# The third kernel row of a 3x3 convolution on the four quarters of TensorE's array, two batches at once, and a new order of every engine's steps

## The chip, the core and the metric

The kernel runs as one program on one core of a Trainium2 chip. The metric is the device time of one execution in microseconds (us), lower is better. TensorE is PE in the profile (its weight loads PEld), VectorE DVE, ScalarE ACT, GpSimd POOL, SyncE SP.

## What is computed

The input x is 32 images of 56 x 56 pixels with 64 channels, all float32:

```python
x = x + relu(conv3x3(group_norm(x, 32 groups), k * 1.001 / (abs(k) + 0.001)))
t = x as (32, 3136, 64)
t = t + attention(layer_norm(t))     # 8 heads, keys normalised over the positions, queries over the 8 of a head
t = t + moe(layer_norm(t))           # 8 experts 64 -> 256 -> 64 with gelu, the best two of a token, softmax of two
```

The convolution is "SAME", stride 1, with 64 channels in and 64 out. Every token goes to two of the eight experts.

## The kernel before

**Pairs and turns.** Images are taken two at a time, 16 pairs. There is one loop over 18 turns. A pair enters in turn n and its work is spread over up to three turns: transposes, group norm and convolution in turn n, attention, router logits and gating mainly in turn n+1, sorting of its tokens into blocks by expert pair in turn n+2. From turn 5 on each turn also runs 12 blocks of 512 tokens through two experts. After turn 17 a tail works off the remaining blocks.

**The order of the steps.** The tables `STEPS` and `BLOCK_STEPS` give every step a slot time for each engine that takes part in it. `program(engine)` sorts an engine's steps by slot modulo `SPAN`; only the resulting order matters, since all engines then run freely and wait on semaphores. Every engine works its list strictly in order. Steps that matter here:

- `tx`: transposes of raw pixels into `xpad`. `norm` r: ACT applies the group norm to 14 rows of both images. `cv` b: 7 rows of the convolution for both images, b = 0 to 7 ("batch"); PE fills one PSUM bank, ACT empties it into `conv_y`.
- `yt` b: PE turns the convolution's output to token order, DVE adds it to `x_tok`. `tok`: SP loads `x_tok`. `ln_m`, `ln_x`, `ln_sq`, `ln_v`, `ln_r`, `ln_c`: the parts of a layer norm; its last one, `ln_c`, on DVE makes what PE needs for `k` and `qv` (attention) or `xg` and `lg` (router logits).
- `qn` b: DVE sums queries' exponentials and takes the reciprocal, POOL multiplies; PE's `qb` turns the result, `out` b multiplies it with the context, DVE adds it to `x_tok`.
- `gate_a`, `route_a` to `route_d`, `queue_a`, `queue_b`: DVE work that chooses experts and gives every token its place (`place_at`). `sc` j: POOL scatters 128 rows to their places, 49 of them a turn, in the following turn.
- Blocks: `b_ld` (SP loads), `b_xt`, `b_h0`, `b_h1`, `b_y0`, `b_y1`, `b_yt` (PE, with gelu and evacuation on ACT, and DVE's weighting and sum of the block before in `b_yt`), `b_sc` (POOL scatters the finished block before it, four DMAs).

Four PSUM banks (`BANKS`) serve all `PRE_KINDS` steps in rotation: a step's bank is that of the fourth such step before it.

**The convolution.** `xpad` holds the padded image twice: partitions 64 to 127 hold image row R, partitions 0 to 63 hold row R-1. One matmul over 128 partitions thus applies two kernel rows (taps 0 and 1). The third kernel row (`conv_w` tiles 3 to 5) reads `xpad` one row further down, where the upper half holds the row wanted; the weights of the lower half are zero. The two images go to output partitions 0 to 63 and 64 to 127, so a batch is six pairs of 128-row, 64-column matmuls with 392 elements each.

## Time and profile before

| | us |
|---|---|
| median of three runs | 3167.38 |
| lowest, highest | 3162.68, 3171.23 |
| the profiled execution's own time | 3160.21 |
| its span | 3158.5 |

The span is what the rows below are measured in, from the first to the last instruction. Engines overlap; a busy share is an average over stages with different limits. A float32 matmul leaves two records, so a batch of the convolution is 24 records. A float32 transpose leaves one.

### The profile page before, as it was taken

The numbers are of one execution on the slowest core, as the hardware profiler recorded it, in microseconds if no ns is written. First come the engines' busy times: TensorE is split into PE (matmuls) and PEld (weight loads), VectorE is DVE, ScalarE is ACT, GpSimd is POOL, SyncE is SP. The second block draws the span as 40 slices with busy tenths as digits, with TensorE's granted clock in tenths as the row PEclk, the third lists the DMA queues.
The fourth block names the chain that finished last, engine by engine and source line by source line (L and its number), as shares of the span: only waits on it lengthen the run. The fifth ranks groups of instructions, "written<-read, shape, count | busy, mean of one in ns | idle before, by whom it ended". The sixth has DMA issues, their size and how long they took to land.

```text
span 3158.5 us, 61022 instructions
## 1 busy us (share of the span) xinstructions
PE 2705.0 (86%) x19054; PEld 1449.6 (46%) x19054; DVE 2206.4 (70%) x5060; ACT 1933.9 (61%) x3314; POOL 1880.9 (60%) x1837
## 2 busy tenths in 40 slices
PE   3878696899999999999999989999999977589996
PEld 2545454554545545454545454554545443134332
DVE  3588889887968687877878887869697875123222
ACT  2345352576766666766667676666676656378784
POOL 0015344265766757575757575666767575767777
PEclk8899797999999999999999999999999988799998
DMA  9404224142526152535344343526151413244442
GB/s 228 114 25 115 78 81 135 53 129 87 158 70 171 54 168 63 165 82 154 92 131 117 121 127 91 152 69 170 58 168 48 145 51 92 76 122 131 122 112 55
DMA packets 406799, 345.83 MB, mean 109 GB/s; under 512 B 258189, under 2 KB 347028, under 8 KB 400656
## 3 DMA queue, kind: packets, MB, share of 16 engines
q1 hardware_dynamic: 343632, 260.62, 30.7%
q0 software_dynamic: 53760, 78.84, 7.4%
q10 hardware_dynamic: 9088, 2.47, 0.5%
q8 instruction: 157, 2.57, 0.3%
q14 instruction: 162, 1.33, 0.1%
HBM read 261.66 MB, written 147.47 MB: 130 GB/s over the span
## 4 chain that ended last, share of the span: by engine, by line
PE 31%; DVE 24%; POOL 19%; issue 16%; DMA 4%; SPq 3%; ACT 2%; ACTq 1%; POOLq 0%; DVEq 0%
POOL rows L732 10%; POOL out L738 9%; PE psum L987 7%; PE psum L1079 5%; PE psum L1088 4%; PE psum L1040 2%; PE psum L1056 2%; PE psum L997 2%; DMA x_tok<-in_x 2%; DVE QT L1335 2%; DVE bns L1438 2%; PE psum L1016 1%; PE psum L1047 1%; DVE lnv L1265 1%; DMA out<-o_sb,xb 1%
## 5 line engine op out<-in xcount | busy, mean ns | idle before, releaser
L732 POOL DMA_INDIRECT rows<-R,place_at x784 | 813.6, 1038 | 397.9 <-issue 282.6
L738 POOL DMA_INDIRECT out<-o_sb,xb x624 | 660.0, 1058 | 499.3 <-DVE o_sb L1574 329.0
L987 PE MATMUL psum<-xpad,conv_w 128*64 128x392 f32 x3072 | 532.5, 498 | 21.7 <-ACT xpad L815 20.1
L891 ACT ACTIVATE h_sb<-psum,w2b 128x512 f32<-128x512 f32 x624 | 395.0, 686 | 214.7 <-PE psum L1079 197.0
L1079 PE MATMUL psum<-xts,w1b 64*128 64x512 f32 x1248 | 379.7, 687 | 21.1 <-ACT h_sb L891 19.6
L987 PEld LDWEIGHTS psum<-xpad,conv_w 128*64 128x64 f32 x3072 | 216.8, 136 | 331.2 <-issue 320.7
L1088 PE MATMUL psum<-h_sb,w2b 128*64 128x512 f32 x1248 | 319.5, 618 | 16.1 <-ACT h_sb L891 16.1
L738 POOL DMA_INDIRECT out<-o_sb,xpad x272 | 270.8, 996 | 97.0 <-issue 84.5
L714 POOL TENSOR_TENSOR QT<-QT,q_sum 112x512 f32<-112x512 f32 x112 | 123.4, 1124 | 253.9 <-DVE q_sum L1521 253.0
L1010 PE MATMUL psum<-WT,conv_y 128*112 128x256 f32 x896 | 229.2, 393 | 13.4 <-DVE conv_y L1279 7.8
L974 PE MATMUL psum<-ident,raw 112*128 112x112 f32 x896 | 140.3, 302 | 95.8 <-ACT xpad L840 33.3
L840 ACT COPY xpad<-psum 128x448 f32<-128x448 f32 x224 | 136.4, 652 | 114.7 <-PE psum L974 106.9
L921 ACT ACTIVATE h_sb<-psum,VT 128x512 f32<-128x512 f32 x272 | 164.6, 688 | 65.7 <-PE psum L1142 64.9
L1010 PEld LDWEIGHTS psum<-WT,conv_y 128*112 128x112 f32 x896 | 156.7, 181 | 95.2 <-issue 48.5
L822 ACT COPY VT<-psum 112x256 f32<-112x256 f32 x224 | 80.0, 370 | 184.4 <-PE psum L1010 183.9
L974 PEld LDWEIGHTS psum<-ident,raw 112*128 112x128 f32 x896 | 107.2, 162 | 169.5 <-issue 83.3
L1568 DVE TENSOR_TENSOR y_w<-psum,xb 128x512 f32<-128x512 f32 x156 | 107.3, 688 | 100.6 <-PE psum L1105 98.7
L815 ACT ACTIVATE xpad<-xpad,gn 128x784 f32<-128x784 f32 (+2 forms) x160 | 159.3, 1026 | 19.8 <-DVE gn L1469 18.1
L997 PE MATMUL psum<-ident,conv_y 128*64 128x64 f32 x3136 | 128.5, 244 | 48.1 <-DVE x_tok L1477 47.4
L1265 DVE TENSOR_REDUCE lnv<-ln_sq 128x7 f32<-128x448 f32 x224 | 137.1, 612 | 38.3 <-ACT ln_sq L805 38.1
L997 PEld LDWEIGHTS psum<-ident,conv_y 128*64 128x64 f32 x3136 | 118.2, 157 | 91.9 <-DVE x_tok L1477 51.9
L897 ACT ACTIVATE y_sb<-psum,w1b 128x512 f32<-128x512 f32 x156 | 107.0, 686 | 74.4 <-PE psum L1088 72.5
(230 smaller groups left out, 5178.3 us busy)
## 6 DMA issues: line engine op xcount, KB each, us to landing
rows<-rows SPq DMA_DIRECT2D x236, 264.0 KB, 6.3
xb<-rows SPq DMA_DIRECT2D x156, 264.0 KB, 2.7
x_tok<-in_x SPq DMA_DIRECT2D x16, 1568.0 KB
w2b<-w2x SPq DMA_DIRECT2D x312, 65.0 KB
w1b<-w1x SPq DMA_DIRECT2D x312, 64.2 KB
xpad<-rows SPq DMA_DIRECT2D x68, 264.0 KB, 2.7
raw<-in_x SPq DMA_DIRECT2D x32, 448.0 KB
raw<-in_x SPq DMA_DIRECT2D x32, 440.0 KB
```

Source lines behind the costliest of these rows:

```text
L732: pool.indirect_dma_start(rows[:, :], bass.IndirectOffsetOnAxis(ap=place_at[:, j:j + 1], axis=0), R[:, j, :], None) \
L738: pool.indirect_dma_start(out_rows, bass.IndirectOffsetOnAxis(ap=block_rows[:, t, COL_ID:COL_ID + 1].bitcast(U32), axis=0), tokens[:, t, : ...
L815: ins = act.activation(part, part, ACT.Identity, bias=shift[h, :], scale=scale[h, :])
L891: act.activation(h_sb[:, e, q, :], psum[:, HB0 + e, :], ACT.Gelu, bias=w2b[:, i, e, 2 * C + q:2 * C + q + 1]).then_inc(S["h_ready"], 1)
L921: act.activation(h_sb[:, e, q, :], psum[:, HB0 + 2 * q + e, :], ACT.Gelu, bias=t_w2[:, k % TAIL_RING, e, 2 * C + q:2 * C + q + 1]).then_in ...
L974: ins = pe.transpose(dst[:, TQ * r:TQ * r + TQ], raw[0:TQ, 4 * grp + r, :], ident[0:TQ, 0:TQ])
L987: ins = pe.matmul(dst[64 * i:64 * i + 64, 0:CBL], conv_w[:, t, :], xpad[:, i, r0:r0 + CROWS, dx:dx + HW], start=(t == 0), stop=(t == 5))
L997: ins = pe.matmul(dst[h, C * j:C * j + C], cols[:, JB * b + j, :], ident[:, h], start=True, stop=True)
L1010: ins = pe.matmul(dst[0:LC, 256 * c:256 * c + 256], t[:, o:o + LC], WT4[:, 0:2, :].rearrange("p w m -> p (w m)"), start=True, stop=True)
L1079: ins = pe.matmul(psum[:, HB0 + e, :], w1b[h, i, 128 * q:128 * q + 128], xts[h, i % 2, :], start=True, stop=True)
L1088: ins = pe.matmul(psum[64 * e:64 * e + 64, YB, :], w2b[:, i, e, C * q:C * q + C], h_sb[:, e, q, :], start=(q == 0), stop=(q == 1))
L1265: dve.tensor_reduce(var[:, js], ln_sq[:, :, :], AX.X, ALU.add).then_inc(S["var_dve"], 1)
```

## The change

The first kernel rows stay as they are. The third row is issued once for two batches, after the 128-row matmuls of the second. For the even batch it reads the lower half of `xpad` (partitions 0 to 63, one row further), for the odd batch the upper half, with real weights in both halves of `conv_w` 3 to 5; with two images that is four 64 x 64 quarters, and 12 matmuls instead of 24 zero-padded half ones. An even batch's bank is reported full only then. One more weight load at the start fills the lower half. The tables are replaced; slots alone change, and the number of steps.

```diff
-    ("cv", CONV_BATCHES, 0, dict(
-        pe=(57.29, 62.98, 82.72, 94.73, 103.22, 107.54, 129.95, 137.06,),
-        act=(64.53, 68.79, 87.6, 105.73, 108.1, 114.92, 139.88, 150.85,))),
+    ("cv", CONV_BATCHES, 0, dict(
+        pe=(59.02, 65.13, 82.72, 82.73, 103.22, 103.23, 129.95, 129.96,),
+        act=(68.32, 68.53, 85.92, 89.03, 109.63, 115.18, 139.88, 150.85,))),
...
                 load(conv_raw[h, 0:3, :], conv[i].rearrange("x ci co -> ci x co"))
+                load(conv_raw[h, 3:6, :], conv[2].rearrange("x ci co -> ci x co"))
...
-            load(conv_raw[64:128, 3:6, :], conv[2].rearrange("x ci co -> ci x co"))
...
                     pe.wait_ge(*at("norm_act", n, 1 + last_row // 14))
-                    for t in range(6):
-                        r0, dx = CROWS * b + t // 3, t % 3
+                    for dx in range(3):
                         for i in range(2):
-                            ins = pe.matmul(dst[64 * i:64 * i + 64, 0:CBL], conv_w[:, t, :],
-                                            xpad[:, i, r0:r0 + CROWS, dx:dx + HW], start=(t == 0), stop=(t == 5))
+                            pe.matmul(dst[64 * i:64 * i + 64, 0:CBL], conv_w[:, dx, :],
+                                      xpad[:, i, CROWS * b:CROWS * b + CROWS, dx:dx + HW], start=(dx == 0), stop=False)
+                    if b % 2 == 0:
+                        return
+
+                    for dx in range(3):
+                        for half in range(2):
+                            h = slice(64 * half, 64 * half + 64)
+                            r0 = CROWS * (b - 1 + half) + 2 - half
+                            for i in range(2):
+                                ins = pe.matmul(bank_of(n, name, b - 1 + half)[64 * i:64 * i + 64, 0:CBL], conv_w[h, 3 + dx, :],
+                                                xpad[h, i, r0:r0 + CROWS, dx:dx + HW], start=False, stop=(dx == 2))
+                            if dx == 2 and half == 0:
+                                ins.then_inc(S[f"pre_full{place(n, (name, b - 1))[0]}"], 1)
```

Other steps that move: SP's `tok` goes ahead of the turn's last `b_ld`; DVE's `queue_a` goes ahead of the first three `yt`; PE's `b_h0` of block 6 goes ahead of `m`, and `norm` 2 and `cv` evacuations shift a few places on ACT.

**PE, in a turn with blocks, from `out` 0 on.** Before; L1040 is `out`, L1079 `b_h`, L1088 `b_y`, L1016 `qb`, L987 `cv`:

```order
1238 L1040 MATMUL psum<-Q,ctx_m 128x448 x2
1239 L1079 MATMUL psum<-xts,w1b 128x512 x2
1240 L987 MATMUL psum<-xpad,conv_w 64x392 x12
1241 L1088 MATMUL psum<-h_sb,w2b 64x512 x4
1242 L1040 MATMUL psum<-Q,ctx_m 128x448
1243 L1016 MATMUL psum<-ident,QT 128x112 x4
```

Of the change (L1047 is `out`, L1086 `b_h`, L1095 `b_y`, L982 the first two kernel rows, L992 the third):

```order
1077 L1086 MATMUL psum<-xts,w1b 128x512 x2
1078 L1042 MATMUL psum<-WT,ctx_m 128x128
1079 L1023 MATMUL psum<-ident,QT 128x112 x8
1080 L1047 MATMUL psum<-Q,ctx_m 128x448 x2
1081 L982 MATMUL psum<-xpad,conv_w 64x392 x12
1082 L992 MATMUL psum<-xpad,conv_w 64x392 x12
1083 L1095 MATMUL psum<-h_sb,w2b 64x512 x4
1084 L1047 MATMUL psum<-Q,ctx_m 128x448
```

Batches 2 and 3 now both stand between `out` 1 and `out` 2, where batch 2 alone stood; batch 3 stood before `out` 6.

**DVE, at the start of a turn.** Before, behind `b_yt` 0 (L1477 is `yt`, L1388 to L1400 `queue_a`, L1258 `ln_m`; some rows of `queue_a` lie between):

```order
3138 L1574 TENSOR_TENSOR o_sb<-y_w,xb 128x256
3139 L1477 TENSOR_TENSOR x_tok<-psum,x_tok 128x448 x2
3140 L1388 TENSOR_TENSOR QT<-slot_row,cls 128x56
...
3151 L1400 TENSOR_REDUCE q_col<-QT 128x2x2
3152 L1258 TENSOR_REDUCE lnv<-x_tok 128x7 x2
3153 L1477 TENSOR_TENSOR x_tok<-psum,x_tok 128x448
```

Of the change (L1484 is `yt`, L1395 to L1407 `queue_a`, L1265 `ln_m`):

```order
3877 L1581 TENSOR_TENSOR o_sb<-y_w,xb 128x256
3878 L1395 TENSOR_TENSOR QT<-slot_row,cls 128x56
...
3889 L1407 TENSOR_REDUCE q_col<-QT 128x2x2
3890 L1484 TENSOR_TENSOR x_tok<-psum,x_tok 128x448 x3
3891 L1265 TENSOR_REDUCE lnv<-x_tok 128x7
3892 L1484 TENSOR_TENSOR x_tok<-psum,x_tok 128x448
```

`queue_a` moves ahead of `yt` 0 and 1, and `yt` 2 ahead of the first `ln_m`.

**POOL, from the start of a turn to the first `qn`.** Before (L732 is `sc`, L738 a block's four scatters, L714 `qn`):

```order
134 L732 DMA rows<-R,place_at 121344x132 x2
135 L738 DMA out<-o_sb,xb 100352x64 x4
136 L732 DMA rows<-R,place_at 121344x132 x6
137 L738 DMA out<-o_sb,xb 100352x64 x4
138 L732 DMA rows<-R,place_at 121344x132 x4
139 L738 DMA out<-o_sb,xb 100352x64 x4
140 L732 DMA rows<-R,place_at 121344x132
141 L738 DMA out<-o_sb,xb 100352x64 x4
142 L732 DMA rows<-R,place_at 121344x132 x21
143 L738 DMA out<-o_sb,xb 100352x64 x4
144 L714 TENSOR_TENSOR QT<-QT,q_sum 112x512 x2
```

Of the change (L728 is `sc`, L734 a block's scatters, L710 `qn`):

```order
137 L728 DMA rows<-R,place_at 121344x132 x2
138 L734 DMA out<-o_sb,xb 100352x64 x4
139 L728 DMA rows<-R,place_at 121344x132 x10
140 L734 DMA out<-o_sb,xb 100352x64 x8
141 L728 DMA rows<-R,place_at 121344x132 x2
142 L734 DMA out<-o_sb,xb 100352x64 x4
143 L728 DMA rows<-R,place_at 121344x132 x20
144 L734 DMA out<-o_sb,xb 100352x64 x4
145 L710 TENSOR_TENSOR QT<-QT,q_sum 112x512 x2
```

The number ahead of `qn` is the same, 34 and 20; five of the `sc` are taken earlier, four ahead of `b_sc` 1 and 2 and one ahead of `b_sc` 3, so that 20 instead of 21 stand behind `b_sc` 3.

## Rows read from the trace of the kernel before

**Rows 1.** The page: busy time, share of the span and instructions

```profile
PE 2705.0 (86%) x19054; PEld 1449.6 (46%) x19054; DVE 2206.4 (70%) x5060; ACT 1933.9 (61%) x3314; POOL 1880.9 (60%) x1837
```

**Rows 2.** Busy time by stretch: length, then PE, PEld, DVE, ACT, POOL, clock, DMA

```profile
411.00:545.00 134.00, 102.31 (x860) 66.68 (x859) 115.06 (x272) 58.66 (x107) 56.72 (x58) 0.85 0.29 85
...
1526.00:1696.00 170.00, 156.25 (x1148) 84.64 (x1146) 134.47 (x308) 113.57 (x195) 111.64 (x106) 0.96 0.41 117
```

**Rows 3.** Timeline of POOL: start, length, operation, idle before it and its releaser

```profile
1557.17 2.13 POOL L714 TENSOR_TENSOR QT<-QT,q_sum 112x512 f32<-112x512 f32 x2
...
1686.64 0.99 POOL L738 DMA_INDIRECT out<-o_sb,xb  x1 [1.88 <-DVE o_sb L1574]
...
1726.52 2.12 POOL L714 TENSOR_TENSOR QT<-QT,q_sum 112x512 f32<-112x512 f32 x2
```

**Rows 4.** Timeline of DVE around the first `qn`

```profile
1548.12 0.55 DVE L1521 RECIPROCAL q_sum<-q_sum 112x64 f32<-112x64 f32 x1
```

**Rows 5.** Timeline of PE around the first `qn`

```profile
1534.69 1.13 PE L1079 MATMUL psum<-xts,w1b 64*128 64x512 f32 x4
1535.75 4.17 PE L987 MATMUL psum<-xpad,conv_w 128*64 128x392 f32 x24
...
1546.54 1.15 PE L1031 MATMUL psum<-KT,VT 112*64 112x64 f32 x32
...
1558.42 0.98 PE L1016 MATMUL psum<-ident,QT 112*128 112x112 f32 x4 [5.84 <-POOL QT L714]
```

**Rows 6.** Timeline of PE from `out` 1 to the first `xg`

```profile
1567.82 4.17 PE L987 MATMUL psum<-xpad,conv_w 128*64 128x392 f32 x24
...
1573.64 1.02 PE L1040 MATMUL psum<-Q,ctx_m 128*128 128x448 f32 x2
...
1587.81 8.12 PE L987 MATMUL psum<-xpad,conv_w 128*64 128x392 f32 x48
...
1597.21 1.47 PE L1047 MATMUL psum<-ident,keys 128*128 128x128 f32 x12
```

**Rows 7.** Timeline of DVE over the same stretch

```profile
1571.53 0.67 DVE L1519 TENSOR_REDUCE q_sum<-QT 112x64 f32<-112x512 f32 x1
...
1574.70 0.68 DVE L1551 SCALAR_TENSOR_TENSOR x_tok<-psum,bkr,x_tok 128x448 f32<-128x448 f32 x1 [1.43 <-PE psum L1040]
...
1586.42 0.69 DVE L1551 SCALAR_TENSOR_TENSOR x_tok<-psum,bkr,x_tok 128x448 f32<-128x448 f32 x1 [1.33 <-PE psum L1040]
1588.66 0.62 DVE L1265 TENSOR_REDUCE lnv<-ln_sq 128x7 f32<-128x448 f32 x1 [1.55 <-ACT ln_sq L805]
...
1591.70 0.62 DVE L1265 TENSOR_REDUCE lnv<-ln_sq 128x7 f32<-128x448 f32 x1 [0.70 <-ACT ln_sq L805]
...
1595.36 1.70 DVE L1279 TENSOR_TENSOR keys<-keys,lnv 128x448 f32<-128x448 f32 x3
```

**Rows 8.** Timeline of DVE at the start of a turn

```profile
1647.24 1.15 DVE L1477 TENSOR_TENSOR x_tok<-psum,x_tok 128x448 f32<-128x448 f32 x2 [0.95 <-DMA x_tok<-in_x]
...
1651.30 1.15 DVE L1258 TENSOR_REDUCE lnv<-x_tok 128x7 f32<-128x448 f32 x2
1652.37 0.61 DVE L1477 TENSOR_TENSOR x_tok<-psum,x_tok 128x448 f32<-128x448 f32 x1
```

**Rows 9.** Timeline of PE at the same place

```profile
1653.03 1.76 PE L997 MATMUL psum<-ident,conv_y 128*64 128x64 f32 x28 [3.69 <-DVE x_tok L1477]
```

**Rows 10.** Timeline of PE and of DVE in a turn without blocks, at `out` 2

```profile
441.43 4.17 PE L987 MATMUL psum<-xpad,conv_w 128*64 128x392 f32 x24
...
446.59 0.68 DVE L1551 SCALAR_TENSOR_TENSOR x_tok<-psum,bkr,x_tok 128x448 f32<-128x448 f32 x1 [0.34 <-PE psum L1040]
```

**Rows 11.** Timelines of PE and ACT in the first turn

```profile
69.23 34.48 PE L987 MATMUL psum<-xpad,conv_w 128*64 128x392 f32 x192 [7.51 <-ACT xpad L815]
...
64.98 5.96 ACT L815 ACTIVATE xpad<-xpad,gn 64x784 f32<-64x784 f32 x6 [15.83 <-DVE gn L1469]
...
18.84 0.63 ACTq L766 DMA_DIRECT2D conv_y<-in_L_conv_kernel  x1
```

128 lines of the change are left out of this document (64 added, 64 removed).

## The prediction, as it was put on record

> **What bounds the kernel now.** The page comes first, for the shares: PE is busy 86% of the span, DVE 70%, POOL 60% [rows 1]. Busy time by stretch splits that up. A turn with blocks takes about 170 us and PE works 156.25 of them, DVE 134.47 and POOL 111.64; a turn without blocks takes 134 us, of which DVE works 115.06 and PE 102.31 [rows 2]. So PE looks like the bound of the long turns and DVE of the short ones. That is not enough: four pairs of batches a turn get shorter, and each is worth only what the wait behind it gives back. So I followed one turn round through the timelines.
>
> I start at the first `qn` on POOL, 1557.17 in one turn and 1726.52 in the next, 169.35 apart [rows 3]. The queries' sums were ready at 1548.12 + 0.55 [rows 4], yet POOL multiplied 8.5 us later: it had its scatters to issue first. PE sat idle 5.84 us for it at `qb` 0 [rows 5]. That is stretch C: from `b_sc` 3 at 1686.64, which had waited 1.88 us for DVE's result of a block, to 1726.52, POOL issues 29 scatters back to back, 39.88 / 29 = 1.375 us each [rows 3]. Stretch A runs from `qb` 0 to the logits. PE works without a gap, through `cv` 2, 3, 4, 5, to the first `xg` at 1597.21 [rows 6], but DVE is close behind: its `ln_c` came at 1595.36 [rows 7]. Then DVE gates and routes to the turn's end. Stretch B is the next start of a turn: DVE takes two `yt`, `queue_a`, two `ln_m` and only then `yt` 2 at 1652.37 [rows 8], and PE, which needs that bank, waits 3.69 us, to 1653.03 [rows 9]. From there PE leads to the block that `b_sc` 3 waits for. `cv` 0 and 1 lie ahead of the 5.84 us idle, so a faster PE there waits longer; `cv` 6 and 7 lie under DVE's routing.
>
> **The matmuls.** Two batches in a row take 8.12 us and one 4.17 [rows 6], so 24 records, 12 slots with two records at a time, cost 3.95 us: 0.329 a slot. The third row of two batches is 12 slots now. On four quarters its 24 records need 6: 12 - 6 = 6 slots of 0.329, 1.97 us saved. No row shows four quarters at once. Two column halves run together, as those slots show. Two row halves do too: four records of 64 rows and 512 elements take 1.06 us to the next group's start [rows 5], where two slots of 0.329 x 512 / 392 = 0.430 make 0.86 and four would make 1.72. They write two banks, as the quarters will. I take the product of the two. The 0.20 over 0.86 is what changes of the array's shape cost at both ends, 0.1 each; the pair gets one more. Weight loads don't bind: 32 loads and matmuls of 64 columns and 64 elements took 1.15 us [rows 5], 0.036 each, so 24 need 0.86 us of the 1.97. A pair of batches goes from 8.12 to 8.12 - 1.97 + 0.1 = 6.25 us. Bounds: 6.15, and 8.12 if only two quarters run together.
>
> The Trainium skill (TensorEngine Tiling (Array Packing), Key Properties) says that changing the tiling mode drains the array, which speaks against a third shape inside each pair. It agrees with the trace in that such a change costs something, the 0.20 for two ends; with 0.2 for the one added change instead of 0.1 the sum below moves by 0.1 us a pair, 2 us in all.
>
> **Stretch A.** `out` 2 stood behind `cv` 2 (4.17); now it stands behind 2 and 3 (6.25), 2.1 us later. `b_h0` only changes sides. DVE behind it: `out` 2 to `ln_c` took 1595.36 - 1574.70 = 20.66 us, with waits of 1.33, 1.55 and 0.70 [rows 7], so 17.1 of work. Into that comes `qn` 6 (0.67 and 0.55 [rows 4, 7]), which has moved behind `out` 2: 18.3. `out` 2 is ready 2.1 later, at 1576.8; 1576.8 + 18.3 = 1595.1, and if the 0.70 for ACT stays, 1595.8: where it was. PE gets to `xg` two pairs sooner, 1597.2 - 3.7 = 1593.5, and waits for DVE until about 1596.2. So of 3.7 us saved 1.0 arrives. Bounds: -0.5, if all of DVE's waits stay, to 2.5, if none does.
>
> **Stretch B.** `queue_a` takes 1651.30 - 1648.39 = 2.9 us [rows 8]. `b_yt` 0 ends at 1646.3, just ahead of the 0.95 us wait for `x_tok` [rows 8]. The new order: 1646.3 + 2.9 + 0.6 for `yt` 0 = 1649.8. In the new order on PE, `yt` 3 stands ahead of `tx` 0,1 and 0,2, and needs `yt` 0's bank only. So it starts at 1649.9 instead of 1653.03: 3.1 us. `x_tok` must have landed by 1649.2; it landed at 1647.2, and its load moves ahead of a `b_ld` on SP, so it comes sooner. What is queued behind: that `b_ld` 11 now waits behind `tok`, which waits for the last `rw`; its rows are for a block three later. PE works without large gaps from there to the block of `b_sc` 3, so that comes 3.1 sooner. Bounds: 1, if DVE (full in the same stretch) leads instead, to 4.
>
> **Stretch C.** 28 scatters instead of 29 behind `b_sc` 3: 1.4 us. The four `sc` moved ahead of `b_sc` 1 delay it by 5.5 us; DVE's sum in `b_yt` 3 waits for those rows to be out, and by my reckoning (20 issues from the turn's first `sc`, then 5 us to land) they are, some 4 us ahead.
>
> A turn with blocks: 1.0 + 3.1 + 1.4 = 5.5 us. Stretch A counts in 11 turns (5 to 15), B and C in 12 (5 to 16): 11 x 1.0 + 12 x 4.5 = 65 us.
>
> **Turns 1 to 4.** DVE is the bound. It waited 0.34 us for `out` 2, behind a `cv` of 4.17 [rows 10]. Now it waits 2.1 us longer and has `qn` 6 (1.2) behind that wait instead of ahead: 3.3 us lost, none of it made up. The order of `yt` gives perhaps 1.3 back. Net 2 us slower each, 8 in all; bounds 0 and 14.
>
> **The first turn.** Eight batches take 34.48 us in one go [rows 11]; four pairs save 4 x 1.9 = 7.6. But ACT now has `norm` 2 and 3 behind two evacuations each, and six activations of `norm` take 5.96 us [rows 11], 2.0 for two: about 1 us of wait twice. One more weight load costs 0.63 on ACT's queue [rows 11], and ACT's wait for all of them has moved ahead of its first two evacuations, 1.3. Net 3.7 saved. The tail has no part of the change.
>
> **Sum:** 65 - 8 + 4 = 61 us. Against the profiled execution: 3160.2 - 61 = 3099. That one ran 7 us under the median of three, within 0.3%; the four together centre on 3165, and 3165 - 61 = 3104. I take 3103.
>
> **The rivals.**
> 1. *All that PE saves arrives.* For it: PE's 156 of 170 us. Against it: the idle 5.84 and the DVE chain two microseconds behind PE. Then 4 pairs x 1.87 = 7.5 in 11 turns, and B and C as above: 82 + 54 + 4 = 140, near 3025; half of that, with A at 2.5 and `cv` 6 and 7 counting, is 3075. Chance 0.10.
> 2. *The quarters overlap only in part.* Loads of neighbouring quarters could wait for each other, or only two quarters run at once. Then a pair takes 8.12 again; `out` 2 comes 2 us later still, and DVE has no slack left: A is -1.0, turns 1 to 4 lose 16, the first turn gains none. 54 - 11 - 16 - 4 = 23: 3142. Against it: 24 loads beside 24 matmuls fit without a gap in `cv` today. The Trainium skill (TensorE: Matmul & The Clock Gate, The mechanism) says that weight loads overlap running matmuls only when the row group differs, which would serialise two quarters of a half; the 3.95 us for 24 loads and matmuls on two column halves of all rows disagree with it. Chance 0.13.
> 3. *The new order gives nothing.* B's gain is taken by DVE, which is as full as PE there, and DVE's wait for `out` 2 isn't made up (A -2). 12 x 1.9 - 22 - 8 + 4 = about 0: 3155 to 3172. Chance 0.10.
> 4. *Slower: quarters run one after another.* The third row takes 24 slots, 7.9 us, the pair 3.95 + 7.9 = 11.8. On PE in stretch A that is 7.4 more than before, 3.7 in the other two places partly hidden. 11 x (7.4 + 1.5) - 54 + 4 x 7 + 14 = +86: 3250. It decides from a pair of 9.4 us on, where 3.2 us more than my 6.25 meet 11 turns, 4 short turns and 4 pairs of the first: 19 x 3.2 = 61. Against it: both kinds of halves overlap. Chance 0.07.
>
> **How the numbers follow.** The forecast has 0.60, with its own range 3080 to 3130 from the bounds of A and B. A measurement of this kernel can't tell less than about 0.3%, 10 us, from no change. Faster by more than that: the forecast, rivals 1 and 2, 0.83. Within it: most of rival 3, 0.09. Slower: rival 4 and a little of 3, 0.08. The range, 3050 to 3150, leaves out rivals 3 and 4 and the far half of 1.
>
> **What the profile after would show.** The third row of two batches: 24 records in 2.0 to 2.2 us, two batches together in 6.2. Period of a turn with blocks about 164. DVE's wait for `out` 2 up from 1.43 to 4 or 5 us, the wait of PE for `xg` on DVE up from nothing to 2 or 3. The 3.69 us of `yt` 3 halved or gone. From `b_sc` 3 to `qn` 0 about 38.5 us. PE's idle ahead of `qb` 0 longer, as `cv` 0 and 1 give nothing. Turns 1 to 4 longer by some 2 us. It is wrong if the quarter records start in pairs one slot apart, if `b_sc` 1 holds up DVE's sum, or if the period ends in a wait that I haven't named.

## The result, and the profile after

The changed kernel takes 3135.77 us (median of 4 runs, 3130.79 to 3139.38) where the one before took 3165.03 (3162.66 to 3171.23): ratio 0.9903, 95% interval 0.9881 to 0.9926. It is 29 us faster, about 1%. I had forecast 61, and 3103 us; 3135.77 lies outside the forecast's own range of 3080 to 3130. The profiled execution has a span of 3128.8 us against 3158.5, so the difference of the spans, 29.7 us, can stand for that of the medians. Single parts of a profiled execution are less firm than the sum: a second profile of the same changed kernel (e12 below) has 162.9 instead of 160.3 us in the first of them.

To see where the 30 us of the spans come from, I cut both traces at the first `qn` on POOL of each turn, the mark of the prediction. All times in us:

| | before | after | difference | forecast |
|---|---|---|---|---|
| start to the first `qn` | 166.9 | 160.3 | -6.6 | -3.7 |
| turns 1 to 4 (periods between first `qn`s) | 546.3 | 575.5 | +29.2 | +8 |
| the eleven long periods | 1851.4 | 1805.8 | -45.6 | -60.5 |
| from there to the end | 593.9 | 587.2 | -6.7 | -4.5 |
| span | 3158.5 | 3128.8 | -29.7 | -61 |

Two thirds of the miss, 21 of 31 us, lie in the four short periods, which are the forecast's turns 1 to 4. (I number a turn below by the `qn` that opens its period: turn 1 after the change is the second short period, opened at 299.44, and turn 2 the third, opened at 442.48; in the kernel before, turn 2 is opened at 432.81.) The page's line of shares answers to [rows 1]; PE's work fell by 84 us, DVE's not at all. The number of PE's records is 19054 in both kernels: the third row of two batches takes 12 matmuls, 24 records, before and after. Where "The change" says "12 matmuls instead of 24", it is the time that halved and not the number; four of the new ones run at once where two of the old ones did.

```profile
PE 2621.0 (84%) x19054; PEld 1382.3 (44%) x19054; DVE 2207.4 (71%) x5060; ACT 1934.3 (62%) x3314; POOL 1871.6 (60%) x1837
```

Busy time by stretch, columns as in [rows 2]: first one long period, then turns 1 and 2.

```profile
1559.10:1723.40 164.30, 149.77 (x1142) 79.43 (x1142) 132.36 (x306) 113.97 (x196) 110.34 (x106) 0.97 0.42 121
```
```profile
299.44:442.48 143.04, 101.63 (x856) 66.53 (x852) 116.66 (x271) 57.89 (x106) 57.90 (x57) 0.80 0.27 82
442.48:582.24 139.76, 97.94 (x860) 62.91 (x858) 116.72 (x271) 57.50 (x106) 57.31 (x57) 0.82 0.30 84
```

**A long turn came near its forecast.** The timeline of PE shows `qb` 0, two batches with their third row, the first `xg`, and `yt` 3:

```profile
1560.37 0.57 PE L1023 MATMUL psum<-ident,QT 112*128 112x112 f32 x4 [1.98 <-POOL QT L710]
...
1569.43 4.17 PE L982 MATMUL psum<-xpad,conv_w 128*64 128x392 f32 x24
1573.53 2.21 PE L992 MATMUL psum<-xpad,conv_w 64*64 64x392 f32 x24
...
1598.57 1.70 PE L1054 MATMUL psum<-ident,keys 128*128 128x128 f32 x12 [1.27 <-DVE keys L1286]
...
1652.62 1.03 PE L1004 MATMUL psum<-ident,conv_y 128*64 128x64 f32 x28 [1.20 <-DVE x_tok L1484]
```

The timeline of DVE, at `out` 2 and at `ln_c`, and that of POOL, with `qn` 0, `b_sc` 3 and the next `qn` 0:

```profile
1578.60 0.68 DVE L1558 SCALAR_TENSOR_TENSOR x_tok<-psum,bkr,x_tok 128x448 f32<-128x448 f32 x1 [5.47 <-PE psum L1047]
...
1597.80 1.70 DVE L1286 TENSOR_TENSOR keys<-keys,lnv 128x448 f32<-128x448 f32 x3
```
```profile
1559.12 2.12 POOL L710 TENSOR_TENSOR QT<-QT,q_sum 112x512 f32<-112x512 f32 x2
...
1684.57 0.99 POOL L734 DMA_INDIRECT out<-o_sb,xb  x1 [1.31 <-DVE o_sb L1581]
...
1723.42 2.12 POOL L710 TENSOR_TENSOR QT<-QT,q_sum 112x512 f32<-112x512 f32 x2
```

The third row's 24 records take 2.21 us and the pair 1575.74 - 1569.43 = 6.31 (forecast 6.25). DVE waits 5.47 us for `out` 2, up from 1.43 [rows 7], yet `ln_c` comes 38.7 us behind `qn` 0, against 38.2 before [rows 3, 7]: most of the wait is made up. The marks of the turn, in us behind its `qn` 0:

| | before | after | sooner | forecast |
|---|---|---|---|---|
| `xg` [rows 6] | 40.04 | 39.45 | 0.6 | 1.0 (A) |
| `yt` 3 [rows 9] | 95.86 | 93.50 | 2.4 | 4.1 (A and B) |
| `b_sc` 3 [rows 3] | 129.47 | 125.45 | 4.0 | 4.1 |
| next `qn` 0 [rows 3] | 169.35 | 164.30 | 5.05 | 5.5 (A, B and C) |

The end agrees, the way there less so. At `yt` 3 only 2.4 of the 4.1 us had come. The other 1.7 came between `yt` 3 and `b_sc` 3, where the forecast had nothing. There the kernel before ran at a granted clock of 0.92 and the changed one at 1.00: behind its wait of 3.69 us the 28 records of `yt` 3 took 1.76 us [rows 9], behind the wait of 1.20 they take 1.03. Ten long turns of the kernel before have this wait: where it was 3.40 to 4.03 us (six turns) `yt` 3 takes 1.76, where it was 2.36 (four turns) 1.03. That A and B together gave 4.0 us is in part luck.

One sign went the other way. The forecast had PE's idle time ahead of `qb` 0 longer; it fell from 5.84 [rows 5] to 1.98 us, and in the other long turns from 4.6 to 5.9 before to at most 2.3 after. PE ends its contexts 3.9 us later against `qn` 0: 2.0 of them are there when ACT ends the keys' exponentials, ahead of the pair's second batch, and the rest arises in the pair. In a long turn the idle time hid that delay. A short turn has no such time.

**A short turn lost 6 to 8 us.** In turn 2, these are the timelines of ACT, PE and DVE of the changed kernel from just ahead of `qn` 0 to `ln_c`:

```profile
437.90 3.19 ACT L861 ACTIVATE QT<-QT 112x3584 f32<-112x3584 f32 x1 [2.09 <-DVE QT L1514]
441.14 0.89 ACT L846 ACTIVATE conv_y<-psum 128x392 f32<-128x392 f32 x2
```
```profile
435.06 3.85 PE L982 MATMUL psum<-xpad,conv_w 128*64 128x392 f32 x12 [0.86 <-DVE QT L1503]
438.84 2.21 PE L992 MATMUL psum<-xpad,conv_w 64*64 64x392 f32 x24
441.69 0.65 PE L1030 MATMUL psum<-ident,keys 128*112 128x128 f32 x4 [0.64 <-ACT conv_y L846]
```
```profile
450.83 0.35 DVE L1551 SCALAR_TENSOR_TENSOR ctx_m<-psum,kred,mix_bv 128x128 f32<-128x128 f32 x1 [0.64 <-PE psum L1042]
...
455.56 2.61 DVE L1268 SCALAR_TENSOR_TENSOR keys<-lnv,x_tok 128x448 f32<-128x448 f32 x2
460.31 0.69 DVE L1558 SCALAR_TENSOR_TENSOR x_tok<-psum,bkr,x_tok 128x448 f32<-128x448 f32 x1 [2.13 <-PE psum L1047]
...
478.15 2.23 DVE L1286 TENSOR_TENSOR keys<-keys,lnv 128x448 f32<-128x448 f32 x4
```

The same places in the kernel before, DVE and then ACT:

```profile
439.25 0.35 DVE L1544 SCALAR_TENSOR_TENSOR ctx_m<-psum,kred,mix_bv 128x128 f32<-128x128 f32 x1 [0.64 <-PE psum L1035]
...
462.77 1.70 DVE L1279 TENSOR_TENSOR keys<-keys,lnv 128x448 f32<-128x448 f32 x3
```
```profile
426.04 0.50 ACT L850 ACTIVATE conv_y<-psum 128x392 f32<-128x392 f32 x1
428.23 3.19 ACT L865 ACTIVATE QT<-QT 112x3584 f32<-112x3584 f32 x1 [1.68 <-DVE QT L1507]
```

Read them in order. The mix (the `ctx_m` row) comes 439.25 - 432.81 = 6.4 us behind `qn` 0 before, and 8.4 after: 1.9 us lost ahead of it. From the mix to `out` 2 it is 446.59 - 439.25 = 7.3 us before [rows 10] and 460.31 - 450.83 = 9.5 after: 2.1 lost, as PE has a pair of 6.31 us ahead of `out` 2 and not a batch of 4.17. From `out` 2 to `ln_c` it is 16.2 and 17.8: 1.7 lost, of which `qn` 6, now behind `out` 2, is 1.2. So `ln_c` is 5.7 us late. The two `ln_x` ahead of `out` 2 take 2.61 us where two take 1.2 elsewhere, but that costs nothing here: DVE's wait comes behind them and ends with PE's `out` 2, so with faster ones the wait would be 3.5 and not 2.13 us.

In turn 1 there is another piece. Busy time from `ln_c` to the last logits, in turn 1 and in turn 2, with the granted clock in the third column from the right:

```profile
334.50:349.30 14.80, 14.01 (x142) 11.98 (x144) 5.36 (x14) 8.16 (x22) 0.00 (x0) 0.55 0.01 2
478.10:488.50 10.40, 9.04 (x144) 7.57 (x146) 5.29 (x15) 7.21 (x22) 0.00 (x0) 1.00 0.01 2
```

The same matmuls take 14 us of PE in one and 9 in the other: in turn 1 the stage ran almost wholly at the lower level of TensorE's clock (1.2 GHz), in turn 2 at 2.4. All four short periods, change against before in us, and the granted clock of the stage from `ln_c` to the last logits (before, it is 0.98 to 1.00 in all four):

| period | `qn` 0 to `ln_c` | `ln_c` to last logits | from there to `qn` 0 | sum | clock of the stage |
|---|---|---|---|---|---|
| first | +5.7 | +1.3 | +1.1 | +8.1 | 0.84 |
| second (turn 1) | +5.1 | +4.4 | -1.3 | +8.2 | 0.55 |
| third (turn 2) | +5.7 | +0.1 | +0.4 | +6.1 | 1.00 |
| fourth | +5.6 | +4.5 | -3.3 | +6.8 | 0.55 |

So 22 of the 29 us lie ahead of `ln_c`, in every turn alike. The clock of the logits' stage takes 10 more, of which a part comes back behind it.

How long DVE waited for an output projection in the whole run (total, times, longest), before and after:

```profile
DVE x_tok L1551 <- PE psum L1040: 34.8, 26, 2.0
```
```profile
DVE x_tok L1558 <- PE psum L1047: 74.8, 16, 6.2
```

Only some 10 of the 74.8 us belong to the four short turns (3.60, 2.13, 2.13 and 2.41). The rest lies in the long ones, where most of it is made up.

### The profile page after: what moved, and what is told of

Same layout as the page of the kernel before. It is cut to its first block, busy times and chain, and to the rows that moved or that the text cites. A ratio compares the mean times of both kernels' runs of the same rounds, so it can differ in the third digit from the quotient of the medians.

```text
span 3128.8 us, 61068 instructions
## 1 busy us (share of the span) xinstructions
PE 2621.0 (84%) x19054; PEld 1382.3 (44%) x19054; DVE 2207.4 (71%) x5060; ACT 1934.3 (62%) x3314; POOL 1871.6 (60%) x1837
## 4 chain that ended last, share of the span: by engine, by line
DVE 31%; PE 25%; POOL 18%; issue 16%; ACT 5%; SPq 2%; DMA 1%; ACTq 1%; POOLq 0%; DVEq 0%
POOL out L734 9%; POOL rows L728 9%; PE psum L1086 4%; PE psum L982 3%; PE psum L1095 3%; DVE lnv L1272 2%; PE psum L1063 2%; DVE bns L1445 2%; PE psum L1054 2%; PE psum L992 2%; DVE lnv L1265 2%; DVE QT L1342 2%; DVE y_w L1575 1%; PE psum L1004 1%; ACT ln_sq L801 1%
## 5 line engine op out<-in xcount | busy, mean ns | idle before, releaser
L728 POOL DMA_INDIRECT rows<-R,place_at x784 | 814.2, 1038 | 418.9 <-issue 281.6
L734 POOL DMA_INDIRECT out<-o_sb,xb x624 | 655.8, 1051 | 484.0 <-DVE o_sb L1581 319.7
L1086 PE MATMUL psum<-xts,w1b 64*128 64x512 f32 x1248 | 371.4, 673 | 23.7 <-ACT h_sb L887 21.2
L1095 PE MATMUL psum<-h_sb,w2b 128*64 128x512 f32 x1248 | 324.4, 631 | 16.1 <-ACT h_sb L887 16.1
L734 POOL DMA_INDIRECT out<-o_sb,xpad x272 | 269.0, 989 | 96.6 <-issue 83.8
L982 PE MATMUL psum<-xpad,conv_w 128*64 128x392 f32 x1536 | 298.1, 536 | 21.2 <-ACT xpad L811 17.6
L710 POOL TENSOR_TENSOR QT<-QT,q_sum 112x512 f32<-112x512 f32 x112 | 120.3, 1086 | 246.0 <-DVE q_sum L1528 244.5
L982 PEld LDWEIGHTS psum<-xpad,conv_w 128*64 128x64 f32 x1536 | 112.3, 147 | 192.6 <-issue 172.8
L970 PE MATMUL psum<-ident,raw 112*128 112x112 f32 x896 | 126.8, 289 | 65.4 <-ACT xpad L836 30.0
L1004 PE MATMUL psum<-ident,conv_y 128*64 128x64 f32 x3136 | 118.9, 235 | 59.0 <-DVE x_tok L1484 56.7
L1095 PEld LDWEIGHTS psum<-h_sb,w2b 128*64 128x64 f32 x1248 | 72.7, 141 | 191.1 <-issue 107.0
L1004 PEld LDWEIGHTS psum<-ident,conv_y 128*64 128x64 f32 x3136 | 110.1, 149 | 98.3 <-DVE x_tok L1484 66.1
```

Source lines behind the costliest of these rows:

```text
L728: pool.indirect_dma_start(rows[:, :], bass.IndirectOffsetOnAxis(ap=place_at[:, j:j + 1], axis=0), R[:, j, :], None) \
L734: pool.indirect_dma_start(out_rows, bass.IndirectOffsetOnAxis(ap=block_rows[:, t, COL_ID:COL_ID + 1].bitcast(U32), axis=0), tokens[:, t, : ...
L982: pe.matmul(dst[64 * i:64 * i + 64, 0:CBL], conv_w[:, dx, :], xpad[:, i, CROWS * b:CROWS * b + CROWS, dx:dx + HW], start=(dx == 0), stop=F ...
L1004: ins = pe.matmul(dst[h, C * j:C * j + C], cols[:, JB * b + j, :], ident[:, h], start=True, stop=True)
L1086: ins = pe.matmul(psum[:, HB0 + e, :], w1b[h, i, 128 * q:128 * q + 128], xts[h, i % 2, :], start=True, stop=True)
L1095: ins = pe.matmul(psum[64 * e:64 * e + 64, YB, :], w2b[:, i, e, C * q:C * q + C], h_sb[:, e, q, :], start=(q == 0), stop=(q == 1))
```

## The experiments

Fifteen runs, in four groups; two of them (e12, e15) repeat a kernel. The table gives the ratio to the kernel before with its interval, and from the profiled execution the four parts of the span (first `qn`; the four short periods; the eleven long ones; the rest).

| run | ratio [95%] | first | short | long | rest |
|---|---|---|---|---|---|
| changed kernel | 0.9903 [0.9881, 0.9926] | 160.3 | 575.5 | 1805.8 | 587.2 |
| the same again, e12 | 0.9919 [0.9900, 0.9938] | 162.9 | 579.3 | 1806.8 | 590.6 |
| e1 halves | 1.0059 [1.0043, 1.0076] | 166.4 | 585.2 | 1832.1 | 589.6 |
| e2 old order | 1.0205 [1.0175, 1.0235] | 166.1 | 579.0 | 1879.8 | 596.7 |
| e7 start of turn back | 1.0028 [1.0014, 1.0042] | 163.2 | 580.4 | 1831.5 | 589.5 |
| e8 POOL back | 0.9978 [0.9964, 0.9991] | 163.2 | 580.5 | 1821.3 | 588.3 |
| e3 filled | 0.9915 [0.9899, 0.9932] | 163.3 | 571.5 | 1803.2 | 588.7 |
| e4 late pair | 0.9874 [0.9855, 0.9893] | 161.0 | 571.7 | 1800.9 | 593.6 |
| e5 outputs first | 0.9888 [0.9856, 0.9920] | 165.7 | 562.9 | 1797.0 | 593.7 |
| e6 outputs first, filled | 0.9967 [0.9952, 0.9982] | 164.2 | 585.6 | 1817.5 | 592.5 |
| e9 even batch in the gap | 0.9852 [0.9832, 0.9873] | 161.6 | 555.7 | 1802.8 | 590.9 |
| e9 again, e15 | 0.9858 [0.9839, 0.9877] | 162.0 | 556.2 | 1805.6 | 589.3 |
| e10 first pair alone | 0.9978 [0.9965, 0.9991] | 166.0 | 571.9 | 1829.8 | 591.5 |
| e11 both | 0.9912 [0.9893, 0.9931] | 163.7 | 569.2 | 1804.9 | 592.8 |
| e13 evacuation ahead | 0.9897 [0.9879, 0.9914] | 166.2 | 559.8 | 1819.3 | 591.7 |
| e14 evacuation only | 0.9911 [0.9895, 0.9926] | 164.6 | 569.5 | 1803.0 | 588.4 |

### What the parts of the change are worth: e1, e2, e7, e8

**e1** keeps the new order and takes the quarters away. The third row is done as before, in 12 matmuls over all 128 rows with zero weights in one half:

```diff
-    conv_w[h, 3 + dx, :], xpad[h, i, r0:r0 + CROWS, dx:dx + HW]
+    conv_w[:, 3 + dx, :], xpad[:, i, r0:r0 + CROWS, dx:dx + HW]   # per batch
```

> The new order of steps, but the third kernel row of two batches as before: 12 zero-padded matmuls over all 128 rows, two at a time, instead of 12 quarters. It prices the quarters alone. Theory 1 (what the two traces suggest): the quarters run four at a time and pay only where PE or DVE's wait for PE leads; a pair of batches goes from about 6.2 back to 8.1 us, a turn with blocks from 164.2 to about 166, the first turn is 7 longer, and turns 1 to 4 stay about even, since PE's idle time ahead of the router logits gets smaller: about 3165. Theory 2: nearly all of the gain is the order's, and the quarters are worth under 8 us: 3136 to 3144.

Measured 3177.07 us, where the kernel before, measured beside it, took 3159.09. Theory 1 had 3165. By the spans the quarters are worth 44.5 us in the new order, 26 of them in the long turns and 10 in the short ones, where theory 1 had nothing. The order without the quarters is slower than the old one.

**e2** keeps the quarters and takes the new order away. The table of before, with only the moves that a pair forces:

```diff
-  pe=(57.29, 62.98, 82.72, 94.73, 103.22, 107.54, 129.95, 137.06)
+  pe=(57.29, 62.98, 82.72, 82.73, 103.22, 103.23, 129.95, 129.96)
-  act=(64.53, 68.79, 87.6, 105.73, ...)
+  act=(64.53, 68.79, 87.6, 87.61, ...)
```

> The quarters with the old tables; only what they demand is moved: PE's batch 3 up to batch 2, 5 to 4, 7 to 6, and ACT's evacuation of batch 3 up to that of 2. Theory 1: the gain of the turns with blocks came from the order at the turn's start (yt, the scatters of POOL), so a period is 168 to 169 instead of 164.2, the short turns are as slow as in the change (140 instead of 133), the first turn is 6 shorter: about 3175, slower than before. Theory 2 (the quarters bring the gain, the order is needed only to hold them): about 3136.

3220.85 us, 46 more than theory 1 had. The long turns average 170.9 us, above the 168.3 of the kernel before. One place where it loses: the evacuation of batch 0 stands ahead of `exp` 1 on ACT but can't begin before the pair is complete, and in turn 2 ACT waited 3.66 us for it. How much of the loss that is, was not measured. The two halves of the change need each other: each alone is a loss, together they gain.

**e7** puts the start of the turn back (stretch B), **e8** POOL's order up to the first `qn` (stretch C):

```diff
 # e7: yt, ln_m, ln_x, ln_sq, ln_v, route_d, queue_a, queue_b as before, so for yt
-  dve=(166.09, 166.41, 166.74, 169.95, 172.63, 177.55, 180.86)
+  dve=(164.87, 165.43, 170.04, 173.25, 175.93, 177.55, 180.86)
 # e8: sc 0..33 and b_sc 0..4 as before, so for b_sc
-  pool=(6.77, 24.09, 31.2, 39.86, 69.05, ...)
+  pool=(4.99, 15.46, 29.42, 38.08, 67.27, ...)
```

> The changed kernel with the steps at the start of the turn (yt on PE and VectorE, the first LayerNorm's sums, differences and variances, route_d, queue_a and queue_b on VectorE, the squares on ACT) back at the times of the order before; quarters and all else stay. My prediction put 3.1 us for each of 11 long turns on this part. If right: long turns 3 us longer (167 to 168 us instead of 164), total +30 to +35 us, ratio to before about 1.000. Rival (the gain from place_at to the next qn 0, 81.7 to 77.0 us, comes from the quarters or from POOL's order): within 10 us of the changed kernel, 0.990 to 0.993.

> The changed kernel with the first 34 row scatters and the first five block scatters of a turn on POOL back at the times of the order before (29 row scatters follow the fourth block scatter instead of 28, and the second one comes earlier). My prediction put 1.4 us for each of 12 turns on this. If right: total +15 to +18 us, ratio to before about 0.996. Rival (POOL isn't what qn 0 waits for any more): the same as the changed kernel within 4 us, 0.990 to 0.992.

Both came near the first theory: 35 and 20 us above the changed kernel, where it had 30 to 35 and 15 to 18. The long periods grow by 25.7 us in e7 and 15.5 in e8: 2.3 and 1.4 a turn, where the forecast had 3.1 and 1.4. In e8 the 1.4 is a mean of turns that differ (from 0.5 us shorter to 3.8 longer). The timeline of POOL in one long turn of e8, from `b_sc` 3 to `qn` 0, takes 39.93 us, and in the same turn of the changed kernel 38.71:

```profile
2032.05 0.99 POOL L791 DMA_INDIRECT out<-o_sb,xb  x1 [1.88 <-DVE o_sb L1638]
...
2071.98 1.09 POOL L767 TENSOR_TENSOR QT<-QT,q_sum 112x512 f32<-112x512 f32 x1
```
```profile
2012.95 0.99 POOL L734 DMA_INDIRECT out<-o_sb,xb  x1 [1.32 <-DVE o_sb L1581]
...
2051.66 1.10 POOL L710 TENSOR_TENSOR QT<-QT,q_sum 112x512 f32<-112x512 f32 x1
```

### What lengthens the short turns: the wait for an output (e3, e4, e5, e9)

My first theory after the result was the clock of the logits' stage, with DVE's wait for `out` 2 as the rival. **e3** fills PE's wait ahead of `xg` 0 with matmuls that nobody reads, in turns without blocks. **e4** puts pair 2/3 behind `out` 5, and `qn` 6 ahead of `out` 2 again:

```diff
 # e3, ahead of the first xg
+for _ in range(4):
+    pe.matmul(psum[:, 1, :], ident[:, :], WT4 (512 columns), start=True, stop=True)
 # e4
-  pe=(59.02, 65.13, 82.72, 82.73, ...)      # cv 0, 1, 2, 3
+  pe=(59.02, 65.13, 92.8, 92.81, ...)
-  qn dve=(..., 90.47)                       # qn 6
+  qn dve=(..., 85.23)
```

> The change, and in turns 1 to 4 alone four more matmuls of constants (128 x 128 by 512 elements, 3.4 us in all at full clock) into an unused bank ahead of the first router-logits transpose, where PE sat idle 3.35 us and then ran at half clock for 13 us. Their result is not used. Theory 1: part of the loss in turns 1 to 4 is TensorE's granted clock, which fell to 1.2 GHz in that idle time; with the gap filled the stage from the first xg to the last lg takes 9 us instead of 13.5, and the run is 4 x 4 = 16 us shorter: 3120. Theory 2: the loss is only the order's chain over DVE, ACT and POOL; no change or some us longer: 3136 to 3140.

> The change, with the middle of the turn put back: batches 2 and 3 together behind out 5 instead of ahead of out 2, their evacuations behind b_xt 7, DVE's qn 6 ahead of out 2, and POOL's qn 4 to 6 ahead of sc 36 again. Theory 1: DVE no longer waits for out 2, its ln_c comes about 5 us sooner in turns 1 to 4 and PE fills the time with the pair, so the clock holds too: 7 us less in each, a turn with blocks within 1 us of 164.2, 3136 - 28 = about 3108. Theory 2 (PE leads in the turns with blocks and only the sum of its work counts, the short turns lose elsewhere): 3130 to 3140.

e3 had the effect on the clock that theory 1 wanted: the granted clock of the logits' stage is 1.00 in all four short turns, where the changed kernel has 0.84, 0.55, 1.00 and 0.55, and in turn 1 the stage takes 9.1 us from the first `xg`. The gain was 4 us and not 16: turn 1 went from 143.0 to 140.0 us, the fourth period from 153.6 to 152.8, the others stayed. The added matmuls take 3.70 us and hold up `xg` themselves: in turn 1 it comes 2.7 us behind `ln_c` and not 0.8. So of the 29 us the clock is worth 4, or somewhat more without the time of the added matmuls.

e4 left the short turns at 139.8 to 140.0 too, where theory 1 had 7 us less in each. The reason shows where DVE waits in e4. The timeline of DVE in turn 2 (`qn` 0 at 440.69): the mix, the last output, `ln_c`.

```profile
448.98 0.35 DVE L1608 SCALAR_TENSOR_TENSOR ctx_m<-psum,kred,mix_bv 128x128 f32<-128x128 f32 x1 [0.65 <-PE psum L1099]
...
467.89 0.69 DVE L1615 SCALAR_TENSOR_TENSOR x_tok<-psum,bkr,x_tok 128x448 f32<-128x448 f32 x1 [3.08 <-PE psum L1104]
...
475.06 3.39 DVE L1343 TENSOR_TENSOR keys<-keys,lnv 128x448 f32<-128x448 f32 x6
```

The wait had moved from `out` 2 to `out` 6, the output now behind the pair. **e5** puts the pair behind all outputs, and **e9** then moves its even batch into PE's wait ahead of the last output:

```diff
 # e5 on e4
-  pe=(59.02, 65.13, 92.8, 92.81, ...)       act=(..., 99.3, 99.4, ...)
+  pe=(59.02, 65.13, 100.8, 100.81, ...)     act=(..., 107.2, 107.3, ...)
 # e9 on e5
-  pe=(59.02, 65.13, 100.8, 100.81, ...)
+  pe=(59.02, 65.13, 95.5, 100.81, ...)      # out 6 stands at 100.74
```

> This kernel is the late-pair one (run e4_late_pair) with one more move: the convolution pair 2/3 stands on PE behind all seven output projections, straight ahead of pair 4/5, and its evacuation on ACT behind that. Question: what lengthens turns 1 to 4 from 131-135 us (before) to 139-143 (change). In turn 2 of before VectorE runs from the mix (qn 0 + 6.4 us) to ln_c (+30.0) almost without a gap, 23.6 us; with the change it needs 27.3 (8.4 to 35.7), in e4 26.1 with one wait of 3.08 us for the last output, which stands behind the pair. Theory A (these turns are bounded by VectorE in this stretch, TensorE's saving is worth nothing there, and each pair ahead of an output adds a wait of 2 to 3 us for VectorE): without a pair ahead of an output VectorE needs 24 us again, ln_c at qn 0 + 32 to 33, short turns 137 to 138 us instead of 140, 8 to 12 us less than e4 in all: ratio to before about 0.984. Theory B (the loss is the clock of TensorE after its idle times alone): the turns stay at 140, with the lost time in matmuls at the half clock: ratio 0.987 as e4. Theory C (the loss arises before qn 0 and between qn 0 and the mix only, 1.9 us): VectorE's wait goes, but something else, ACT or the keys' banks, holds ln_c at +34.

> As e5_outs_first, but the even batch of pair 2/3 (12 matmuls, 2.2 us) stands ahead of the last output projection, where TensorE waited 1.16 us in e5. In e5 VectorE needed 23.3 us from the mix to ln_c (8.4 to 31.7) in turn 2 and TensorE was late instead: the two pairs ended at +34.5, so xg began 2.8 us behind ln_c. If the short turns of e5 are now bounded by TensorE in this stretch, xg begins 1 us earlier and each short turn takes 135.6 to 136 us instead of 136.7: 3 to 4 us less in all than e5. If the chain behind the last output (VectorE) is still the bound, they take 137 to 137.7. Ratio to before 0.987 either way, so the turns decide, not the total.

In the turns theory A of e5 held, but for the first. Turns 1 and 2 take 136.8 and 136.6 us, the fourth period 149.3 instead of 152.0, the first 140.3 instead of 139.8; and in turn 2 (`qn` 0 at 442.72) DVE goes from the mix to `ln_c` in 23.4 us, as in the kernel before:

```profile
450.95 0.35 DVE L1608 SCALAR_TENSOR_TENSOR ctx_m<-psum,kred,mix_bv 128x128 f32<-128x128 f32 x1 [0.64 <-PE psum L1099]
...
474.35 2.77 DVE L1343 TENSOR_TENSOR keys<-keys,lnv 128x448 f32<-128x448 f32 x5
```

The total does not show it: the ratio is 0.9888 against e4's 0.9874, with intervals that overlap, where I expected 0.984. Over the whole run DVE's wait for outputs is 54.3 us in e4, 1.1 in e5 and 2.5 in e9; e5's row:

```profile
DVE x_tok L1615 <- PE psum L1104: 1.1, 5, 0.2
```

In e5 PE was late instead: its `xg` came at 477.16, 2.8 us behind `ln_c`. In e9 (`qn` 0 at 434.19, `ln_c` at 465.92) it comes 1.9 us behind, and the turn takes 136.5 us where I expected 135.6 to 136, so this last step gave little there; the first and the last short period got 4.1 and 2.6 us shorter:

```profile
454.22 2.20 PE L1039 MATMUL psum<-xpad,conv_w 128*64 128x392 f32 x12
...
467.80 1.53 PE L1111 MATMUL psum<-ident,keys 128*128 128x128 f32 x12
```

e9 beats both kernels: 3117.32 us, and 3115.68 when run again (**e15**). The changed kernel itself, measured again beside e9 (**e12**), took 3139.09 us, so e9 is 22 us faster, with intervals that don't meet. From e4 and e5 the total does not tell e9 apart: their intervals overlap.

> The changed kernel again, unedited, in the same call as the versions above, so that they can be set against it on one chip. If the first measurement stands: ratio to before 0.990, short turns of 139 to 140 us with one or two of 143, where a stretch of half clock covers the logits' stage, and long turns of 163 to 166. If short turns of 143 come and go with the place of the half-clock stretches in a kernel whose instructions are the same, the 3.3 us between 139.8 and 143 are the clock's.

> e9_even_in_gap again, unedited, as the version to beat: ratio to before 0.983 to 0.988, short turns 136 to 136.5, long turns 163 to 166 us.

### What delays the mix: ACT's order (e10, e11, e13, e14)

The 1.9 us ahead of the mix were still open. Two things stood there in the trace: the odd batch of pair 0/1 took 3.85 us for 12 records that take 2.20 elsewhere, and ACT evacuates batch 0 only after `exp` 1. **e10** (on e5) and **e11** (on e9) remove the first: batches 0 and 1 take their third row each by itself, so PE completes batch 0 early, in its idle time.

```diff
+if b < 2:
+    h = slice(64 * b, 64 * b + 64)
+    for dx in range(3):
+        for i in range(2):
+            ins = pe.matmul(dst[64 * i:64 * i + 64, 0:CBL], conv_w[h, 3 + dx, :],
+                            xpad[h, i, CROWS * b + 2 - b:..., dx:dx + HW], ...)
```

> As e5_outs_first, but batches 0 and 1 take their third kernel row each by itself (6 matmuls of 64 rows for one image column half and 6 for the other, two quarters of the array at a time), so that the even batch is complete before the first keys' transposes, in the time in which TensorE waits, as in the kernel before. In the changed kernel the mix comes at qn 0 + 8.4 in turn 2, before at + 6.4, and the 12 matmuls of the odd batch took 3.86 us at the half clock instead of 2.20. Theory (the third rows of both batches behind the keys' wait, and the clock after TensorE's longer idle time, cost these 1.9 us): the mix comes at +6.4 to +6.8, the batch behind the keys takes 4.2 us for 24 records, and short turns take 134.7 to 135.2 us instead of 136.7, 7 us less in all; long turns, which do other work on TensorE there, lose 0 to 1.5 us each, so the total lies between 7 us less and 9 more than e5. Rival (the mix waits for qn 0's own chain, not for TensorE): the mix stays at +8.3.

> e9 and e10 together: short turns 134 to 134.5 us if the two gains add, against 133.6 for before; total 8 to 12 us under e5 if the long turns don't lose. If TensorE is the bound ahead of xg and the mix moves it, the gains add; if only one engine is the bound, the better of the two remains, 135.

Both failed. The mix comes at 9.7 us and not at 6.4 to 6.8, and turns 1 and 2 take 140 us in both, where 134.7 to 135.2 and 134 to 134.5 were expected. Why the mix is late shows in turn 2 of e10, `qn` 0 at 445.22; timelines of PE and ACT:

```profile
439.92 2.19 PE L1045 MATMUL psum<-xpad,conv_w 64*64 64x392 f32 x12
444.27 1.10 PE L1094 MATMUL psum<-ident,keys 128*112 128x128 f32 x4 [2.15 <-ACT conv_y L903]
```
```profile
440.64 3.19 ACT L918 ACTIVATE QT<-QT 112x3584 f32<-112x3584 f32 x1 [2.08 <-DVE QT L1578]
443.74 0.87 ACT L903 ACTIVATE conv_y<-psum 128x392 f32<-128x392 f32 x2
```

PE was done with both batches at 442.1, and the third transpose of the keys still waited 2.15 us for ACT's evacuation, whose turn comes after the 3.19 us of `exp` 1. It needs batch 0's bank: the ring has four, and batch 0, `kt` 0, `kt` 1 and batch 1 hold them. Behind that wait three groups take 1.10, 1.98 and 0.86 us that take 0.65, 1.15 and 0.65 in e5, which is the 1.5 us by which e10's mix is later than e5's. Most of e10's total loss is elsewhere: its long turns are 3.0 us longer each than e5's (0 to 1.5 expected), and that I have not traced. **e13** (on e11) and **e14** (on the changed kernel) put the evacuation ahead of `exp` 1 again, which e10's batches allow:

```diff
-  act=(68.32, 68.53, ...)                   # cv 0, 1; exp 1 stands at 65.68
+  act=(64.53, 68.53, ...)
```

> As e11_both (pair 0/1 takes its third row batch by batch; the even batch of 2/3 ahead of the last output), and ACT evacuates batch 0 ahead of exp.1 again, as before the change. In e10 and e11 PE was through with batches 0 and 1 at qn 0 - 3.1, yet the third transpose of the keys began at -0.95, right behind ACT's evacuation of batch 0, which ACT does after exp.1 (-4.6 to -1.4). Theory (the order of exp.1 and that evacuation, forced by the pairing, costs the 1.9 us): the third transpose begins at about -3.1, the mix comes at +6.4 to +6.9 instead of +9.7, ln_c at 30 to 31, short turns take 133.5 to 135 us instead of 136.5 in e9. Rival (the transposes or contexts wait for something else, or the clock takes it back): the mix stays beyond +8, short turns 136.5 to 140.

> The changed kernel with that alone: pair 0/1 batch by batch, evacuation of batch 0 ahead of exp.1; outputs behind the pair 2/3 as in the changed kernel. Theory: mix at +6.4 to +6.9 instead of 8.4; from there to ln_c still 26 to 27.5 us as VectorE still waits for output 2; ln_c at 33 to 34 instead of 35.7, short turns 138 us without a half-clock stretch on the logits' stage, 141 with one (139.8 and 143 in the changed kernel). Rival: as the changed kernel, 139.8 and 143.

In turn 2 of e13 (`qn` 0 at 439.96), ACT and PE:

```profile
433.19 0.50 ACT L903 ACTIVATE conv_y<-psum 128x392 f32<-128x392 f32 x1
435.38 3.19 ACT L918 ACTIVATE QT<-QT 112x3584 f32<-112x3584 f32 x1 [1.69 <-DVE QT L1578]
```
```profile
436.79 0.65 PE L1094 MATMUL psum<-ident,keys 128*112 128x128 f32 x4
```

The third transpose starts 3.2 us ahead of `qn` 0, as expected, where it had started 0.95 ahead. The mix comes at 447.44 - 439.96 = 7.5 us, from 9.7 in e11, and in e14 at 7.5 too, from 8.4. So ACT's order alone is worth 2.2 us against e11. Against the changed kernel it took both moves, the batches of the first pair one by one and the evacuation ahead, to get 0.9 of the 1.9 us. Expected was a mix at 6.4 to 6.9; a wait of 0.87 us for DVE's `ctx_s` ahead of a later transpose, which the kernel before has not, stands in place of the rest. It brought e14 a gain of 6 us in the short turns and no gain in the total (0.9911 against 0.9903 and 0.9919), and e13 is 14 us slower than e9, which was measured beside it. In e13's short turns PE leads to `xg` in any case: 1.83 us for an output and 3.99 for 12 convolution records stood there at the lower clock. So this step explains but doesn't improve.

### The clock: e6, and turns of one kernel

**e6** is e5 with added matmuls at four places of turns 1 to 4:

```diff
+cols = {("kt", (0,)): (512, 256), ("cv", (1,)): (256,), ("xg", (0,)): (512,)}
+for m in cols of this step: pe.matmul(psum[:, 1, 0:m], ident, WT4 (m columns), ...)
```

> As e5_outs_first, and in turns 1 to 4 TensorE gets matmuls whose result nobody reads, in an idle bank, where it waits: 512 and 256 columns before the first keys' transposes, 256 before the odd batch of pair 0/1, 512 before the first xg. In the changed kernel's turn 2 the odd batch of pair 0/1 behind two such idle times took 3.86 us for 12 matmuls that take 2.20 elsewhere, and with e4's order the stage xg to logits took 12.3 us instead of 9.8. Theory A+B (VectorE's wait and the clock both): the 12 matmuls take 2.2 us, the mix comes at qn 0 + 6.7 instead of 8.3, the logits' stage takes 9.8; short turns 1.7 to 4 us shorter than in e5, 134 to 136 us, total 7 to 15 us under e5: ratio about 0.980. Theory A alone (the clock's loss lies beside a VectorE that is the bound): the same as e5 within 4 us.

Both theories missed: it is 30 us slower than e5 by the medians, and the first three short periods take 143.2 to 143.4 instead of 136.6 to 140.3. The profiled execution is the slowest of e6's ten; of its difference to e5 about 23 us lie in the short periods and 20 in the long ones, where nothing was added. The latter I can't explain. PE in turn 2 of e6 (`qn` 0 at 450.69):

```profile
443.27 2.20 PE L1044 MATMUL psum<-xpad,conv_w 128*64 128x392 f32 x12 [0.42 <-DVE QT L1565]
...
449.74 1.08 PE L1092 MATMUL psum<-ident,keys 128*112 128x128 f32 x4 [2.14 <-ACT conv_y L903]
450.75 1.98 PE L1100 MATMUL psum<-KT,VT 112*64 112x64 f32 x32
```

The odd batch runs at full clock now, in 2.20 us. But what is gained there is lost right after it: PE still waits for ACT until 449.74, and then the transposes and contexts take 1.08 and 1.98 where 0.65 and 1.15 stand in e5. And the 512 columns ahead of `xg` don't fill a gap: PE comes there straight from the convolution, 2.8 us behind `ln_c` in e5 already, so they add 1 us to the path. e6 is thus no clean test of the clock. Over the whole turn the granted clock is lower than without filling, 0.80 against 0.84; first e5's turn, then e6's:

```profile
442.72:579.35 136.63, 95.69 (x862) 61.66 (x860) 115.26 (x271) 57.15 (x106) 58.37 (x58) 0.84 0.30 86
```
```profile
450.69:594.08 143.39, 102.96 (x863) 66.55 (x862) 115.40 (x271) 57.46 (x106) 58.59 (x57) 0.80 0.28 82
```

What the clock of this stage costs a turn is seen best inside one kernel. In e14 turns 1 and 2 have the same instructions. Their logits' stages, from just ahead of `ln_c` to the last logits:

```profile
338.00:350.00 12.00, 10.40 (x158) 7.91 (x152) 6.68 (x19) 8.66 (x24) 0.00 (x0) 1.00 0.01 3
475.00:489.50 14.50, 12.47 (x148) 10.20 (x146) 6.32 (x19) 8.86 (x24) 0.00 (x0) 0.71 0.00 1
```

Turn 1 takes 136.8 us and turn 2 140.1: 3.3 us. e12, the changed kernel again, has the two lengths of 143 and 139.8 as well, with two short turns of 143 instead of one. In the fourth period it is less: e3 at 1.00 is 0.8 us shorter there than the changed kernel at 0.55.

What PE did ahead of a slow stage shows in the four runs that have this stretch in the same order (the changed kernel, e12, e7, e8; 16 short turns). Where PE had waited 3.35 to 3.49 us ahead of `xg` (nine turns), the stage ran at 0.54 to 0.56; where it had waited 1.83 to 1.89 (three turns), at 1.00; where 2.38 to 2.40 (four turns), twice at 0.84 and twice at 0.54. It is no rule for other orders: in e4 and e14, with waits of 1.06 to 1.75 us, the same stage has 0.70 to 0.74 in seven turns and 1.00 in one. What decides it there, I can't say from these runs.

## Why the prediction was wrong

**The step that failed is the term for turns 1 to 4**: "Net 2 us slower each, 8 in all". They lost 7.3 us each, 29 in all, beyond the bound of 14. In turn 2, piece by piece:
- The chain behind `out` 2 was priced nearly right, 3.3 us forecast and 3.8 measured. DVE is the bound there, and e4 and e5 show that its wait follows the pair and vanishes when no output stands behind it; without it three of the four short periods are some 3 us shorter than in e4.
- The mix comes 1.9 us late, and that was put at nothing. A pair of batches completes late, so the evacuation of batch 0 moved behind `exp` 1 on ACT, and the keys' third transpose waits for its bank. I had written that `cv` 0 and 1 "lie ahead of the 5.84 us idle, so a faster PE there waits longer". That sentence is wrong for both kinds of turns: the row came from a long turn, the short ones have no such idle time, and in the long ones it shrank to 1.98 us and hid the delay (the mix comes there 7.2 to 8.0 us behind `qn` 0 before and 6.8 to 9.5 after). e13 against e11 shows ACT's order as a cause. For the changed kernel itself e14 shows 0.9 of the 1.9 us; why DVE is late with `ctx_s` in the rest is open.
- The 1.3 us that I gave back for the order of `yt` did not come: from the last logits on, turn 2 takes 0.4 us more than before.

That makes 3.8 + 1.9 + 0.4 = 6.1 us, the whole of turn 2. In two of the other turns PE's clock was low on the logits' stage besides, and in one partly so; the forecast had no term for it.

**The eleven long periods** gave 45.6 of 60.5 us. Most of the difference lies in the turn that I read: it took 169.35 us, the eleven average 168.3, and 11 times that difference is 11 us. Its wait of 3.69 us at `yt` 3 is 2.36 in four of the others. The average after the change, 164.2, is near the 163.9 that 169.35 - 5.5 gives. Of the three stretches C is confirmed (1.4 forecast, 1.0 in the turn above, 1.4 a turn by e8). B gave less, 2.3 a turn by e7 instead of 3.1. A gave 0.6 instead of 1.0. What made up for both was the clock behind `yt` 3, which the forecast didn't have.

**The first turn** saved 6.6 instead of 3.7 us, but 4.0 in e12, so a part of that is chance. The eight batches took from 70.28 to 98.76, 28.5 us instead of 34.48 [rows 11]. ACT's `norm` made PE wait twice, as forecast, but 0.79 us each time and not 1; the second of the two rows:

```profile
88.19 2.20 PE L982 MATMUL psum<-xpad,conv_w 128*64 128x392 f32 x12 [0.79 <-ACT xpad L811]
```

**The pair of batches** was priced well: 24 records of quarters in 2.21 us (2.0 to 2.2 forecast). Rival 2, quarters that overlap in part, is out, although its 3142 us came nearest to the time: a pair takes 6.31 us and not 8.12. The page TensorE: Matmul & The Clock Gate of the Trainium skill (The mechanism) lets a load overlap running matmuls only with another row group. This trace disagrees: two of the four quarters share a row group, and the 24 loads fitted beside the 24 matmuls without a gap, as the trace before had already suggested; the measurement decides. Rival 1 is out, as a long turn gained 4.1 us on average and not the 12 that it had; rival 3, an order that gives nothing, is out by e7 and e8, and rival 4, quarters one after another, by the 2.21 us.

## What to carry to other kernels

Work that is done for two things at once is done late for the first of them. Before pricing such a change by the engine that gets faster, list for every kind of turn what stands behind the first one's result on each in-order queue: the outputs behind the pair, the evacuation behind the exponential, the bank in the ring. And where one engine is the bound, a faster other engine gains nothing, but its new order can still make the bound engine wait; put the other engine's long piece where nobody waits behind it, as e5 does. Read a slack (an idle time that is to hide something) in every kind of turn, and read a period in more than one turn: here one row stood for turns that lacked it, and one long turn for eleven that were 1 us shorter on average.

## What the runs showed of the hardware that I had not expected

- Four quarters at once cost no more than two: 24 records of 64 rows, 64 columns and 392 elements in 2.21 us, all loads beside them, where e10's 12 records on two quarters take 2.19.
- Matmuls that nobody reads moved TensorE's granted clock either way. In e3, ahead of `xg`, the stage behind them went to 1.00 in all four turns, from 0.84, 0.55, 1.00 and 0.55. In e6, at four places, the granted clock of a turn fell from 0.84 to 0.80 and the turn grew from 136.6 to 143.4 us, a part of it the added work itself.
- A shorter wait came with a higher clock behind it. At `yt` 3 PE's wait fell from 3.69 to 1.20 us, the granted clock from there to `b_sc` 3 was 1.00 instead of 0.92, and that stretch came 1.7 us shorter.
- The Trainium skill (TensorE: Matmul & The Clock Gate, A second HAM failure mode: psum-queue depth-cycling) tells of a kernel whose TensorE idles briefly between groups of matmuls and moves to and fro between its two clock levels. The short turns here agree: with waits of 0.4 to 3.4 us between groups, the granted clock of turns 1 and 2 is 0.80 and 0.82, and the same stage has 0.55 in one and 1.00 in the other. That the waits cause it is not shown.
- A DVE operation on 128x448 (`ln_x`) that mostly takes 0.61 us takes about 2 at one place, beside a multiply of POOL: two of them 2.61 us in turn 2 of the changed kernel, one of them 1.7 to 2.5 in every long turn of the kernel before. In e5's short turns it doesn't happen. I don't know its cause.
